# Another order of the steps of five engines in a two-layer cross-attention and expert kernel

## What was changed

Only the string ORDER differs. It holds the same steps; those of SyncE (`ldx`, `ldk`, `ldv`, `fixed`, `zero`, `xgl`, `wg`, `wd`, `yst`) keep their order among themselves, and those of the other engines stand in another order on each engine. The diff takes up the whole string; its start, the stretch of the second group's gathers and the end are shown.

```diff
@@ the string ORDER @@
-ldx.0 stats.1.0 aggr.1.0 var.1.0 rstd.1.0 norm.1.0 warm.11 xT.1.0 xTe.1.0 ldx.2 ldk.1.0.3 ldk.1.0.1 warm.10 s1.0.1
-ldk.1.0.2 s1.0.2 mask.0 ldx.3 ldx.1 ldk.1.0.0 ldv.1.0.0 fixed stats.1.2 stats.1.1 s1e.0.1 ldv.1.0.1 s1.0.0 s1e.0.2
-s1e.0.0 s1.0.3 aggr.1.1 var.1.1 stats.1.3 s1.1.2 s1e.0.3 rstd.1.1 aggr.1.2 max1.0 norm.1.1 ldv.1.0.3 ldv.1.0.2 s1e.1.2
...
-gat.4.0 maxH.3.2 pT.3.1.3 pTe.3.1.2 pvm.3.1.2 cut.2.0 gat.4.1 x3.0 pT.3.2.0 repH.3.2 ldk.3.2.0 upd.4.0 pTe.3.1.3
-pvm.3.1.3 repL.3.2 gat.5.0 pTe.3.2.0 upd.4.1 cent.0 aTe.1 gat.5.1 pT.3.2.1 maxH.3.3 wo.1 gat.6.0 upd.5.0 pvm.3.2.0
-sq4.0 stats.3.4 upd.5.1 va4.0 aggr.3.4 stats.3.5 rs4.0 var.3.4 rstd.3.4 x3.1 ldv.3.2.2 aggr.3.5 gat.7.0 pTe.3.2.1
-xabs.0 sq4.1 norm.3.4 repH.3.3 warm.1 xT.3.4 xTe.3.4 qT.4 var.3.5 maxL.3.3 maxH.3.4 pT.3.2.2 xmx.0 gat.6.1 upd.7.0
-upd.6.0 repH.3.4 upd.6.1 qTe.4 ldv.3.2.3 rstd.3.5 norm.3.5 s3.4.1 s3e.4.1 s3.4.0 s3.4.3 s3e.4.0 stats.3.6 xinv.0
-s3e.4.3 s3.4.2 maxH.3.5 aggr.3.6 gat.7.1 pTe.3.2.2 s3e.4.2 upd.7.1 repH.3.5 xT.3.5 xTe.3.5 nmax.3 qT.5 qTe.5 ldv.3.3.0
-stats.3.7 maxH.3.6 pairH.4 merge.3 xscl.0 ldv.3.3.2 s3.5.0 s3e.5.0 s3.5.2 cent.1 aggr.3.7 maxH.4.0 s3.5.3 pvm.3.2.1
-rc3.2 pairL.4 var.3.7 rstd.3.7 thr.3 var.3.6 maxL.4.0 repH.4.0 norm.3.7 exp3.3 xT.3.7 s3e.5.3 s3e.5.2 repL.4.0 s3.5.1
...
-pT.3.6.0 repH.7.4 maxH.7.5 repL.7.2 repH.7.5 maxL.7.3 maxH.7.6 up.4.0 merge.7 ldv.3.6.3 thr.7 cut.7.0 va4.5 cut.7.1
-pTe.3.6.0 pvm.3.6.0 pT.3.6.1 cent.5 rs4.5 cut.7.3 pT.3.6.2 pTe.3.6.1 xabs.5 cut.7.2 pvm.3.6.1 up.4.1 pT.3.6.3
-pTe.3.6.2 xmx.5 pvm.3.6.2 gelu.4.0 xinv.5 xdeq.5 rc3.6 xscl.5 gabs.3.0 ldv.3.7.1 pTe.3.6.3 pvm.3.6.3 aTe.6 wo.6
-pT.3.7.0 x3.6 pTe.3.7.0 gmx.3 store.2 pT.3.7.1 ldv.3.7.3 cent.6 pTe.3.7.1 ginv.3 pvm.3.7.0 xmul.5 gelu.4.1 xabs.6 q4.5
-gabs.4.0 gmx.4 pT.3.7.2 q4e.5 ginv.4 sq4.6 va4.6 pvm.3.7.1 rc3.7 gmul.3 pT.3.7.3 rs4.6 xmx.6 up.5.0 xinv.6 pTe.3.7.2
-up.5.1 xscl.6 gmul.4 xmul.6 pTe.3.7.3 h4T.3 ldv.3.7.2 gelu.5.1 pvm.3.7.2 gelu.5.0 pvm.3.7.3 store.1 xdeq.6 h4e.3
-gabs.5.0 aTe.7 gmx.5 ginv.5 q4.6 wo.7 gdeq.5 x3.7 h4T.4 q4e.6 gdeq.3 cent.7 gmul.5 sq4.7 va4.7 up.6.1 rs4.7 xabs.7
-dn.3 h4e.4 up.6.0 fin.3 xmx.7 h4T.5 xinv.7 gelu.6.1 gdeq.4 xscl.7 store.3 dn.4 gelu.6.0 xdeq.7 xmul.7 q4.7 q4e.7
-gabs.6.1 gabs.6.0 gmx.6 up.7.0 h4e.5 ginv.6 up.7.1 gelu.7.0 gelu.7.1 fin.4 gmul.6 gabs.7.0 dn.5 gabs.7.1 store.4 h4T.6
-h4U.6 fin.5 h4e.6 store.5 gdeq.6 h4d.6 gmx.7 dn.6 ginv.7 gmul.7 h4U.7 h4T.7 gdeq.7 fin.6 h4e.7 h4d.7 store.6 dn.7
-fin.7 store.7
+ldx.0 ldx.2 ldk.1.0.3 ldk.1.0.1 ldk.1.0.2 ldx.3 ldx.1 mask.0 stats.1.0 ldk.1.0.0 warm.11 ldv.1.0.0 aggr.1.0 var.1.0
+fixed stats.1.2 rstd.1.0 norm.1.0 xT.1.0 xTe.1.0 s1.0.1 ldv.1.0.1 ldv.1.0.3 ldv.1.0.2 s1.0.3 s1e.0.1 s1.0.2 s1e.0.3
+s1.0.0 s1e.0.2 stats.1.3 s1.1.0 s1e.0.0 stats.1.1 s1.1.1 max1.0 ldk.1.1.0 aggr.1.1 s1e.1.0 s1.1.2 s1e.1.1 ldk.1.1.1
...
+maxH.3.3 pT.3.1.3 wo.0 ldv.3.1.2 thr.2 repH.3.3 ldk.3.2.0 pvm.3.1.1 ldv.3.2.2 maxL.3.2 gat.4.0 exp3.2 x3.0 maxH.3.4
+gat.4.1 pTe.3.1.3 cut.2.0 sq4.0 pvm.3.1.2 cent.0 gat.5.0 repH.3.4 pvm.3.1.3 gat.7.0 pT.3.2.0 aTe.1 ldv.3.2.3 upd.4.0
+pTe.3.2.0 wo.1 xabs.0 ldv.3.3.0 gat.6.0 upd.4.1 stats.3.4 pvm.3.2.0 aggr.3.4 var.3.4 maxH.3.5 rstd.3.4 va4.0 gat.5.1
+rc3.1 norm.3.4 pT.3.2.1 ldv.3.3.2 upd.7.0 xT.3.4 x3.1 xTe.3.4 upd.5.0 qT.4 repH.3.5 gat.6.1 qTe.4 maxH.3.6 cent.1
+rs4.0 s3.4.1 sq4.1 upd.6.0 gat.7.1 repL.3.2 s3.4.2 s3e.4.1 xmx.0 upd.5.1 rc3.2 maxL.3.3 s3.4.0 s3e.4.2 stats.3.5
+upd.6.1 aggr.3.5 s3.4.3 stats.3.6 s3e.4.0 merge.3 xabs.1 pTe.3.2.1 var.3.5 upd.7.1 rstd.3.5 thr.3 stats.3.7 s3e.4.3
+va4.1 norm.3.5 exp3.3 pairH.4 xT.3.5 pT.3.2.2 pairL.4 xTe.3.5 aggr.3.6 qT.5 xinv.0 maxH.4.0 maxL.4.0 qTe.5 pTe.3.2.2
+s3.5.1 xscl.0 repH.4.0 cut.3.0 s3.5.3 s3e.5.1 s3.5.0 s3e.5.3 maxH.4.1 repL.4.0 s3.5.2 s3e.5.0 ldk.3.3.0 ldv.3.3.1
...
+ldv.3.7.2 merge.7 thr.7 gelu.4.0 cut.7.0 xabs.5 pT.3.7.0 cut.7.1 pTe.3.7.0 xmx.5 gabs.3.0 pT.3.7.1 xdeq.5 pvm.3.7.0
+xinv.5 gmx.3 xscl.5 cut.7.2 xmul.5 pTe.3.7.1 ginv.3 gabs.4.0 pT.3.7.2 gmul.3 q4.5 pvm.3.7.1 rc3.6 cut.7.3 q4e.5 x3.6
+pTe.3.7.2 cent.6 sq4.6 xabs.6 up.5.0 store.2 up.5.1 va4.6 pT.3.7.3 h4T.3 rs4.6 pvm.3.7.2 gelu.5.0 xmx.6 xinv.6 xdeq.6
+gmx.4 ginv.4 rc3.7 pTe.3.7.3 gelu.5.1 xscl.6 xmul.6 h4e.3 gabs.5.0 pvm.3.7.3 q4.6 aTe.7 gmul.4 wo.7 q4e.6 h4T.4 x3.7
+gmx.5 up.6.1 sq4.7 cent.7 dn.3 xabs.7 h4e.4 va4.7 ginv.5 gdeq.5 up.6.0 rs4.7 gelu.6.1 gdeq.3 xmx.7 gdeq.4 xinv.7
+xdeq.7 gmul.5 xscl.7 gabs.6.1 xmul.7 fin.3 gelu.6.0 h4T.5 store.3 q4.7 gabs.6.0 dn.4 q4e.7 h4e.5 gmx.6 up.7.1 up.7.0
+ginv.6 fin.4 gelu.7.1 gmul.6 gelu.7.0 gabs.7.1 h4U.6 h4T.6 gabs.7.0 dn.5 h4e.6 h4d.6 store.4 gmx.7 fin.5 gdeq.7 gdeq.6
+ginv.7 store.5 dn.6 gmul.7 h4T.7 fin.6 h4U.7 h4e.7 h4d.7 store.6 dn.7 fin.7 store.7
```

More of the change, by code:

```diff
@@ L75 @@
 ORDER = """
-ldx.0 stats.1.0 aggr.1.0 var.1.0 rstd.1.0 norm.1.0 warm.11 xT.1.0 xTe.1.0 ldx.2 ldk.1.0.3 ldk.1.0.1 warm.10 s1.0.1
-ldk.1.0.2 s1.0.2 mask.0 ldx.3 ldx.1 ldk.1.0.0 ldv.1.0.0 fixed stats.1.2 stats.1.1 s1e.0.1 ldv.1.0.1 s1.0.0 s1e.0.2
-s1e.0.0 s1.0.3 aggr.1.1 var.1.1 stats.1.3 s1.1.2 s1e.0.3 rstd.1.1 aggr.1.2 max1.0 norm.1.1 ldv.1.0.3 ldv.1.0.2 s1e.1.2
-s1.1.1 s1e.1.1 exp1.0 aggr.1.3 var.1.3 s1.1.0 ldk.1.1.0 pT.1.0.0 s1e.1.0 ldk.1.1.1 s1.1.3 s1e.1.3 pTe.1.0.0 ldk.1.1.3
-xT.1.1 pT.1.0.1 ldk.1.1.2 ldk.3.0.1 xTe.1.1 max1.1 exp1.1 pvm.1.0.0 var.1.2 rstd.1.2 pTe.1.0.1 s1.2.0 mask.1 pT.1.0.2
@@ L81 @@
[L81 to L130, removed]
@@ L131 @@
-GU.1.9 ldk.3.2.2 repH.2.0 xgTe.1.10 silu.1.9 pTe.3.0.1 down.1.8 wg.1.11 ye.1.8 maxL.2.0 wd.1.11 wg.1.12 pT.3.0.2
-pTe.3.0.2 nmax.2 GU.1.10 silu.1.10 upc.1.9 s3e.3.1 ldk.3.2.1 mul.1.9 xgT.1.11 xgT.1.12 maxH.2.1 yst.1.7 repL.2.0
-merge.1 pvm.3.0.0 repH.2.1 upc.1.10 xgTe.1.12 pvm.3.0.1 thr.1 down.1.9 xgTe.1.11 ldv.3.0.2 nmax.1 ldk.3.2.3 maxH.2.2
-maxL.2.1 GU.1.12 repH.2.2 GU.1.11 repL.2.1 xgl.1.13 mul.1.10 maxH.2.3 wd.1.12 exp3.1 ye.1.9 silu.1.11 down.1.10
-pT.3.0.3 xgT.1.14 pvm.3.0.2 wg.1.13 pTe.3.0.3 pvm.3.0.3 upc.1.11 ye.1.10 maxL.2.2 xgT.1.13 silu.1.12 repH.2.3 wd.1.13
@@ L136 @@
-xgTe.1.14 repL.2.2 upc.1.12 yst.1.8 maxH.2.4 mul.1.11 cut.1.0 pT.3.1.0 down.1.11 xgTe.1.13 maxL.2.3 repH.2.4 aTe.0
-ye.1.11 mul.1.12 wg.1.14 GU.1.13 down.1.12 pTe.3.1.0 ldv.3.1.0 silu.1.13 upc.1.13 pairL.3 yst.1.10 GU.1.14 yst.1.9
-maxH.2.5 mul.1.13 pairH.3 maxL.3.0 ye.1.12 yst.1.11 maxH.3.0 silu.1.14 upc.1.14 repL.3.0 wd.1.14 repH.2.5 repH.3.0
-pT.3.1.1 down.1.13 maxH.2.6 ldv.3.1.1 ye.1.13 yst.1.12 maxL.3.1 pTe.3.1.1 mul.1.14 merge.2 down.1.14 ye.1.14 ldv.3.1.3
-pvm.3.1.0 pT.3.1.2 rc3.1 maxH.3.1 yst.1.13 wo.0 thr.2 repL.3.1 repH.3.1 exp3.2 pvm.3.1.1 maxL.3.2 yst.1.14 ldv.3.1.2
@@ L146 @@
-s3e.4.3 s3.4.2 maxH.3.5 aggr.3.6 gat.7.1 pTe.3.2.2 s3e.4.2 upd.7.1 repH.3.5 xT.3.5 xTe.3.5 nmax.3 qT.5 qTe.5 ldv.3.3.0
-stats.3.7 maxH.3.6 pairH.4 merge.3 xscl.0 ldv.3.3.2 s3.5.0 s3e.5.0 s3.5.2 cent.1 aggr.3.7 maxH.4.0 s3.5.3 pvm.3.2.1
-rc3.2 pairL.4 var.3.7 rstd.3.7 thr.3 var.3.6 maxL.4.0 repH.4.0 norm.3.7 exp3.3 xT.3.7 s3e.5.3 s3e.5.2 repL.4.0 s3.5.1
-xdeq.0 xmul.0 xTe.3.7 s3e.5.1 q4.0 rstd.3.6 maxH.4.1 norm.3.6 pT.3.2.3 pvm.3.2.2 maxL.4.1 cut.3.0 va4.1 q4e.0 repH.4.1
-pairL.5 pairH.5 maxL.5.0 qT.7 pTe.3.2.3 up.0.0 maxH.4.2 xabs.1 ldk.3.3.0 nmax.4 maxH.5.0 pvm.3.2.3 repL.5.0 pT.3.3.0
@@ L151 @@
-ldv.3.3.1 qTe.7 aTe.2 up.0.1 pTe.3.3.0 xT.3.6 repH.5.0 xTe.3.6 pT.3.3.1 pT.3.3.2 rs4.1 maxL.5.1 ldk.3.3.3 repH.4.2
-qT.6 xmx.1 pvm.3.3.0 gelu.0.0 pTe.3.3.1 pTe.3.3.2 maxH.4.3 qTe.6 wo.2 x3.2 maxH.5.1 ldk.3.3.1 cent.2 repL.4.1 gelu.0.1
-ldv.3.3.3 s3.6.1 s3e.6.1 gabs.0.0 sq4.2 repH.4.3 ldv.3.4.2 s3.6.0 s3e.6.0 xabs.2 xinv.1 va4.2 maxL.4.2 gmx.0 rs4.2
-xmx.2 pvm.3.3.1 repH.5.1 xinv.2 maxH.4.4 ginv.0 repL.4.2 pvm.3.3.2 gmul.0 maxH.5.2 ldv.3.4.0 pT.3.3.3 xscl.2 xscl.1
-warm.2 h4T.0 repH.4.4 xmul.1 repL.5.1 repH.5.2 nmax.5 xmul.2 maxL.5.2 maxH.5.3 pTe.3.3.3 h4e.0 maxH.4.5 ldv.3.5.0 q4.2
@@ L156 @@
-maxL.4.3 repH.4.5 exp3.4 s3.6.3 ldk.3.3.2 s3e.6.3 pvm.3.3.3 xdeq.2 aTe.3 repH.5.3 exp3.5 maxH.4.6 rc3.3 s3.6.2 wo.3
-s3e.6.2 s3.7.2 s3e.7.2 s3.7.3 q4.1 repL.5.2 maxH.5.4 ldv.3.5.1 merge.4 maxL.5.3 q4e.2 thr.4 repH.5.4 s3e.7.3 cut.4.0
-warm.4 warm.3 pT.3.4.0 x3.3 maxH.5.5 xdeq.1 dn.0 q4e.1 pairH.6 pairL.6 ldv.3.4.1 sq4.3 cent.3 up.2.0 gelu.2.0 maxH.6.0
-up.2.1 gelu.2.1 pT.3.4.1 xabs.3 pTe.3.4.0 repH.6.0 pT.3.4.2 pTe.3.4.2 pvm.3.4.0 repH.5.5 s3.7.1 maxH.6.1 s3e.7.1
-maxH.5.6 nmax.6 pTe.3.4.1 maxL.6.0 gdeq.0 va4.3 s3.7.0 gabs.2.0 s3e.7.0 merge.5 repL.6.0 ldv.3.4.3 fin.0 thr.5 up.1.0
@@ L161 @@
-gelu.1.0 up.1.1 pT.3.4.3 pvm.3.4.1 pvm.3.4.2 rs4.3 pTe.3.4.3 pvm.3.4.3 xmx.3 cut.5.0 gelu.1.1 maxL.6.1 gmx.2 store.0
-gabs.1.0 aTe.4 ldv.3.5.2 repH.6.1 gmx.1 repL.6.1 pairH.7 rc3.4 xinv.3 maxL.6.2 pT.3.5.0 ginv.1 xscl.3 xdeq.3 maxH.7.0
-pT.3.5.1 repL.6.2 pTe.3.5.1 nmax.7 wo.4 gmul.1 maxH.6.2 exp3.7 x3.4 cent.4 pTe.3.5.0 repH.6.2 ginv.2 repH.7.0 warm.8
-warm.7 warm.6 warm.5 pT.3.5.2 maxL.6.3 gdeq.1 maxH.6.3 h4T.1 pvm.3.5.0 pairL.7 maxH.7.1 h4e.1 repH.6.3 sq4.4 pvm.3.5.1
-va4.4 pTe.3.5.2 xmul.3 exp3.6 gmul.2 dn.1 h4T.2 repH.7.1 maxH.6.4 h4e.2 maxL.7.0 rs4.4 repH.6.4 pvm.3.5.2 q4.3 xabs.4
@@ L166 @@
```

(35 more changed lines are left out.)

56 lines of the change are left out of this document (added).

## The computation

```python
x = x + _L0_xattn_ref(_layernorm(x), ctx_2048, mask_BxS2_bk0)          # softmax(x ctx^T / 16) ctx, masked
x = x + _L0_ffn_ref(_layernorm(x), Wr, Wg, Wu, Wd)                     # top 2 of 8: (silu(x Wg) * (x Wu)) Wd
x = x + _L1_xattn_ref(_layernorm(x), W_qkv, W_o, ..., ctx_2048, ctx_2048, 54)
    # scores = coef * Q ctx^T; thr = top_k(scores, 54)[0][..., -1:]
    # scores = where(scores < thr, -inf, scores); softmax(scores) ctx W_o^T
x = x + _L1_ffn_ref(_layernorm(x), w1, w2)                             # bitlinear, gelu, bitlinear
```

## Where the time went without the edit

| | before |
|---|---|
| time, median of 3 | 407.01 us (406.35 to 410.8) |
| profiled execution: time, span | 405.84 us, 404.0 us |
| busy, share of the span | PE 90%, DVE 71%, ACT 47%, POOL 18% |
| the chain that ended last | PE 56%, DVE 22%, DMA 8%, issue 7% |
| granted TensorE clock, mean | 0.987 |
| DMA | 76.41 MB, mean 189 GB/s |

### One profiled run, no edit

The page is one execution under the profiler, slowest core; times in us unless marked ns, Lnnn a source line. Parts: engine busy times, 40 slices in busy tenths (PEclk is TensorE's granted clock), DMA queues, the critical chain, the costliest instruction groups (busy, mean ns, idle before and its releaser), DMA issues.

```text
span 404.0 us, 7043 instructions
## 1 busy us (share of the span) xinstructions
PE 363.2 (90%) x2244; PEld 292.9 (72%) x2250; DVE 285.7 (71%) x698; ACT 188.4 (47%) x355; POOL 70.9 (18%) x151
## 2 busy tenths in 40 slices
...
GB/s 214 308 228 102 240 348 318 297 277 183 291 320 279 268 213 82 127 211 227 258 271 243 324 306 264 210 163 6 177 106 197 8 8 66 29 239 1 74 26 52
DMA packets 70811, 76.41 MB, mean 189 GB/s; under 512 B 5356, under 2 KB 69496, under 8 KB 70776
## 3 DMA queue, kind: packets, MB, share of 16 engines
...
HBM read 66.91 MB, written 9.04 MB: 188 GB/s over the span
## 4 chain that ended last, share of the span: by engine, by line
PE 56%; DVE 22%; DMA 8%; issue 7%; SPq 2%; ACT 2%; POOL 1%; POOLq 0%; ACTq 0%; DVEq 0%
PE S L945 16%; PE GU L1028 11%; PE A L972 10%; PE O L1038 5%; DVE cand_h L1311 4%; PE A L976 4%; PE T L959 4%; DVE fold L1323 3%; DVE cand_l L1318 3%; DMA wg_ring<-Wu 2%; DMA ys<-y_sb 2%; DMA yg<-ys,idx_u 2%; DVE fold L1328 2%; DMA x_res<-x 2%; DVE row L1347 2%
## 5 line engine op out<-in xcount | busy, mean ns | idle before, releaser
L1028 PEld LDWEIGHTS GU<-xgT,wg_ring 128*128 128x128 f32 x480 | 56.7, 192 | 7.4 <-issue 5.3
L1028 PE MATMUL GU<-xgT,wg_ring 128*128 128x128 f32 x480 | 59.3, 277 | 3.0 <-DMA wg_ring<-Wu 1.3
L695 ACT ACTIVATE pT<-T 128x512 f32<-128x512 f32 (+1 forms) x64 | 32.5, 513 | 47.1 <-PE T L959 41.7
L1311 DVE MAX8 cand_h<-fold 128x8 f32<-128x801 f32 x56 | 54.4, 982 | 0.1
L945 PE MATMUL S<-k_sb,qT 128*128 128x400 f32 (+2 forms) x128 | 49.2, 525 | 3.9 <-issue 1.7
L976 PEld LDWEIGHTS A<-pT,v_sb 128*128 128x128 f32 (+1 forms) x416 | 49.4, 193 | 4.2 <-issue 2.3
L976 PE MATMUL A<-pT,v_sb 128*128 128x128 f32 (+1 forms) x416 | 51.3, 277 | 1.3 <-ACT pT L695 0.7
L972 PE MATMUL A<-v_sb,pT 128*128 128x256 f32 (+1 forms) x208 | 48.5, 380 | 0.0
L945 PE MATMUL S<-k_sb,xT 128*128 128x400 f32 (+2 forms) x128 | 47.3, 504 | 0.9 <-DVE mx1c L1157 0.9
L1323 DVE MATCH_REPLACE8 fold<-cand_h,fold 128x801 f32<-128x801 f32 x48 | 46.8, 977 | 0.0
L1157 DVE CUSTOM_DVE_ANT_0 row<-S,mask_add 128x400 f32<-128x400 f32 (+2 forms) x32 | 17.9, 570 | 35.3 <-PE S L945 23.1
...
## 6 DMA issues: line engine op xcount, KB each, us to landing
...
```

Of the source, the lines that this page charges most:

```text
L695: act.activation(pT[0:r, i % NPT, :, :].rearrange("p a s -> p (a s)")[:, 0:w], t_bank("pT", *key)[0:r, 0:w], ACT.Copy).then_inc(pTe_done, 1)
L1028: mm = pe.matmul(gu_bank(*key)[:, a * F + f * P:a * F + (f + 1) * P], wg_ring[:, w % NWG, a, k, f * P:(f + 1) * P], cols[:, k, :], start=k ...
L1311: dve.max(cand_h[:, t % 2, 8 * r:8 * r + 8], fold[:, t % 2, 0:HALF]).then_inc(maxH_done, 1)
```

## Timing with the edit

Run time went up by 1.1%.

The changed kernel takes 411.03 us (median of 20 runs, 408.84 to 413.44) against 406.26 us for the kernel before in the same comparison (20 runs): ratio 1.011, 95% interval 1.0088 to 1.0133. It is slower by 4.8 us. Its profiled execution took 412.44 us with a span of 410.7 us; the granted clock was 0.981.

What follows compares the result with a forecast made beforehand. TensorE was taken to set the pace up to about 160 us and VectorE from 185 us. Sum: 407.0 + 2.3 (start) - 2 (gathers) - 0.5 (small waits in the experts) = 406.8 us, range 401.0 to 412.5.

Steps and rivals of the forecast that it cites:

- the loss at the start: Start of attention 1: mask ahead of the first xT copy on ScalarE makes the third score product 2.3 us late.
- little behind the start takes the delay up: After the first score products: TensorE has no idle time to take up the 2.3 us, so it counts whole.
- strongest way to be slower: Start's delay passes whole, gathers give nothing back, tile 7's split cut adds 2 us: 411.5 us.
- half a microsecond gained by small waits in the experts: Expert stages: small waits shrink, a gain of 0.5 us in the sum.
- about 2 us gained where the second group's rows are gathered: VectorE, 255 to 278 us: waits of 2.77 and 1.03 us partly vanish, partly move on; gain 2 us.
- the last 27 us move by under 1 us: End: other steps stand between the four parts of tile 7's cut, worth under 1 us either way.

## Afterwards

### Why the prediction was wrong in its sum, though it named the main cause

**The main cause is one step on ScalarE.** The change puts the conversion of the first mask, which waits for its transfer until about 10.4 us, ahead of the copy of the first xT, which ran at 8.3 us before. TensorE waits for that copy, and the stages behind it have little idle time in which to make the delay up. Moving that one step back in the changed kernel brought the ratio from 1.011 to 1.0027; moving it alone in the kernel before gave 1.011. The mechanism was named in the prediction; its size was wrong.

**The failed step: the loss at the start, put at 2.3 us.** The prediction took the copy to follow the mask at once and each product to take 1.4 us, and so had the third score product 2.3 us late. Its chunk was taken 4.05 us late (18.90 against 14.85 us). Two things were missed. The copy started 0.42 us after the mask's end, since ScalarE issues the next mask's transfer in between. And the first product was slow: its chunk was taken 3.05 us after its start, since TensorE had stood idle for 4.89 us and ran at half pace; with 38 transposes put into that gap it took 1.62 us, 1.43 less, and the kernel's ratio fell from 1.011 to 1.0057. With 2.3 the two make 4.15. In the kernel before with only the mask moved, the granted clock from 13 to 19 us is recorded as 0.50, the 1.2 GHz level, after 4.2 us of idle time; in the changed kernel the record shows 1.00 in that stretch, but the weight loads come 0.66 us apart, as in that run. The Trainium skill, "TensorE: Matmul & The Clock Gate", Part 1, states that the array's clock has these two levels and falls to the lower one when TensorE has been idle; the traces agree. By the end of tile 1's scores the place of the mask had cost 4.68 us in the changed order (25.63 us, and 20.95 with the mask put back) and 5.84 us in the order before (27.85 us with the mask moved, and 22.01).

**Right in the main: little behind the start takes the delay up.** TensorE was busy 39.41 of 40 us from 20 to 60 us. Of the 4.68 us in the changed order 4.14 were left at the last step on VectorE, of the 5.84 us in the order before 4.65. The prediction's sum counted the delay whole as well. Its strongest way to be slower, 411.5 us, lies near the measured 411.03 by luck: it was the same 2.3 us at the start with nothing gained at the gathers and 2 us lost at the end (these terms add up to 411.3), where the runs show about twice the loss at the start, a gain in the second half, and 0.66 us lost at the end.

**Not borne out: half a microsecond gained by small waits in the experts.** The runs point to a loss in the rest of the first half, but do not settle it. Two runs share the new second half and have the copy ahead of the mask: with the new first half the ratio was 1.0027 (0.9986 to 1.0067), with the old one 0.9954 (0.992 to 0.9988), intervals that just meet. From the last score chunk of tile 1 to attention 1 of tile 7, three executions of the new order took 142.66 to 143.01 us, the kernel before 140.20, the same with only the mask moved 139.71, but the run with the old first half and the new second one 143.59, after TensorE had waited 2.03 us ahead of one expert block. How a loss there would be made up stays open.

**Borne out in direction: about 2 us gained where the second group's rows are gathered.** The order before up to the first gather and the new order behind it gave a ratio of 0.9954, about 1.9 us gained by the whole second half. That the size fits is in part luck. In that run VectorE's wait for the first gathered row is 0.52 us (before: 2.77) and for tile 4's scores 1.58 (before: 1.03), 1.70 us less together: part of the idle time moved on, as forecast. But two waits for ScalarE's exponential ahead of the cuts of tiles 0 and 2, 2.72 and 1.57 us before, are 0.37 and gone, and the prediction had no term for them; and VectorE does 1.80 us more work in the stretch. What each is worth was not isolated. In the changed kernel's profiled execution the selection is 1.00 us shorter. It did not pay for the start.

**Right: the last 27 us move by under 1 us.** From tile 7's first cut to the last step on VectorE: 23.80 us before, 24.46 after, 0.66 us more; other steps now stand between the cut's four parts. The runs with the new second half show 24.45 or 24.46 as well, and the order before with the mask moved 23.79.

Sum from the two profiled executions: 6.26 us late at the first selection step, 1.00 back, 0.66 lost, 5.92 at the last step on VectorE. Over all runs the medians differ by 4.8 us.
